# Twenty picked fields in place of sixteen, one-hot blocks between VectorE's products, and a load queue with waits

### What does this kernel compute?

```python
e = jnp.stack([tbl_0[ids[:, 0]], ..., tbl_39[ids[:, 39]]], axis=1)
xi, xj = x[:, idx_i, :], x[:, idx_j, :]
t = jnp.einsum('bpe,pef->bpf', xi, W)
p = jnp.einsum('bpf,bpf->bp', t, xj)
h = p @ dense_w + dense_b
z = (h - mu) * jax.lax.rsqrt(var + LN_EPS) * gamma + beta
h = jnp.concatenate([z, dense_ctx], axis=1)
h = jnp.maximum(h @ W_top1 + b_top1, 0.0)
h = jnp.maximum(h @ W_top2 + b_top2, 0.0)
y = h @ W_top3
```

### Which lines change?

- Fields 3, 5, 7 and 9 (tables of 1,250 rows) are picked as well. Picked chunks are 0, 1, 3, 4 and 6, with 8, 8, 8, 8 and 10 blocks (42, before 32); gathered chunks are 2, 5, 7, 8 and 9 (40 gathers, before 48).
- VectorE makes 26 of the blocks at given places, before a given product each, and ScalarE the other 16. The ring of blocks has 14 places, before 16.
- The row numbers come with the gather's ids in one load. The load queue of SyncE has a new order, and waits at three places until the gathered rows of chunks 2, 5 and 7 have landed.
- The places of ScalarE's copies between its blocks are others, and 22 warm-up matmuls stand at the start, before 34.

```diff
-HOT_FIELDS = [6, 8, 10, 11, 12, 15, 19, 21, 22, 23, 25, 31, 33, 36, 37, 39]
+HOT_FIELDS = [6, 8, 10, 11, 12, 15, 19, 21, 22, 23, 25, 31, 33, 36, 37, 39, 3, 5, 7, 9]
...
-HOT_CHUNKS = (0, 1, 3, 6)
-GATHER_CHUNKS = (2, 4, 5, 7, 8, 9)
-
-HOT_K = {0: 8, 1: 8, 3: 8, 6: 8}
+HOT_CHUNKS = (0, 1, 3, 4, 6)
+GATHER_CHUNKS = (2, 5, 7, 8, 9)
+
+HOT_K = {0: 8, 1: 8, 3: 8, 4: 8, 6: 10}
 
 ONES = [(J, k) for J in HOT_CHUNKS for k in range(HOT_K[J])]
-ONES_RING = 16
-DVE_HOT, ACT_HOT = HOT_CHUNKS[:2], HOT_CHUNKS[2:]
+ONES_RING = 14
+
+DVE_BEFORE = {
+    (0, 0): 0, (0, 1): 0, (0, 2): 0, (0, 3): 0, (0, 4): 0, (0, 5): 0,
+    (1, 0): 0, (1, 1): 0, (1, 2): 0, (1, 4): 2, (1, 5): 2, (1, 6): 2,
+    (3, 0): 4, (3, 2): 4, (3, 4): 4, (3, 6): 6,
+    (4, 0): 7, (4, 2): 8, (4, 3): 9, (4, 5): 10, (4, 6): 10,
+    (6, 0): 16, (6, 2): 18, (6, 4): 19, (6, 6): 20, (6, 8): 21,
+}
+ACT_ONES = [q for q, block in enumerate(ONES) if block not in DVE_BEFORE]
...
 LOADS = [
-    ('idx', 0), ('row_no', 0), ('ids', 0), ('table', 0), ('ids', 3), ('w', 0), ('ids', 1), ('table', 1), ('ident', 0),
-    ('dw', 0), ('table', 3), ('w', 1), ('ids', 6), ('w', 2), ('dw', 1), ('table', 6), ('w', 3), ('dw', 2), ('w', 4),
-    ('dw', 3), ('const', 0),
+    ('idx', 0), ('ids', 0), ('table', 0), ('ids', 1), ('w', 0), ('table', 1), ('dw', 0), ('ids', 3), ('table', 3),
+    ('ident', 0), ('w', 1), ('gathered', 2), ('ids', 4), ('table', 4), ('dw', 1), ('ids', 6), ('w', 2), ('table', 6),
+    ('gathered', 5), ('dw', 2), ('w', 3), ('gathered', 7), ('w', 4), ('dw', 3), ('const', 0),
 ]
...
-_COPY_AFTER = [3, 6, 6, 8, 11, 16, 16, 16, 16, 16]
+_COPY_AFTER = [2, 4, 6, 8, 11, 13, 16, 16, 16, 16]
...
-WARM_START, WARM_STATS, WARM_NORM = 34, 4, 3
+WARM_START, WARM_STATS, WARM_NORM = 22, 4, 3
...
+            elif step == 'gathered':
+                nc.sync.wait_ge(s_x[n], GATHERED)
...
-            for q, (J, k) in enumerate(ONES):
-                if J not in DVE_HOT:
-                    continue
+            def ones(q):
+                J, k = ONES[q]
                 if k == 0:
                     dve.wait_ge(s_hot_ids[J], 16)
                 if q >= ONES_RING:
...
+            dve.wait_ge(s_ids, 16)
             for o, (J, units) in enumerate(OPS):
                 n = len(units)
+                for block, before in DVE_BEFORE.items():
+                    if before == o:
+                        ones(ONES.index(block))
                 if o == 2 * FIRST_BATCH[J]:
                     dve.wait_ge(s_cols, J + 1)
```

More of the change, by code:

```diff
@@ L78 @@
 LOADS = [
-    ('idx', 0), ('row_no', 0), ('ids', 0), ('table', 0), ('ids', 3), ('w', 0), ('ids', 1), ('table', 1), ('ident', 0),
-    ('dw', 0), ('table', 3), ('w', 1), ('ids', 6), ('w', 2), ('dw', 1), ('table', 6), ('w', 3), ('dw', 2), ('w', 4),
-    ('dw', 3), ('const', 0),
-]
-_BLOCKS = [('ones', q) for q, (J, k) in enumerate(ONES) if J in ACT_HOT]
-_COPY_AFTER = [3, 6, 6, 8, 11, 16, 16, 16, 16, 16]
-ACT_STEPS = [step for n in range(len(_BLOCKS) + 1)
-             for step in [('copy', J) for J in range(CHUNKS) if _COPY_AFTER[J] == n] + _BLOCKS[n:n + 1]]
+    ('idx', 0), ('ids', 0), ('table', 0), ('ids', 1), ('w', 0), ('table', 1), ('dw', 0), ('ids', 3), ('table', 3),
+    ('ident', 0), ('w', 1), ('gathered', 2), ('ids', 4), ('table', 4), ('dw', 1), ('ids', 6), ('w', 2), ('table', 6),
+    ('gathered', 5), ('dw', 2), ('w', 3), ('gathered', 7), ('w', 4), ('dw', 3), ('const', 0),
+]
+_COPY_AFTER = [2, 4, 6, 8, 11, 13, 16, 16, 16, 16]
+ACT_STEPS = [step for n in range(len(ACT_ONES) + 1)
+             for step in [('copy', J) for J in range(CHUNKS) if _COPY_AFTER[J] == n] + [('ones', q) for q in ACT_ONES[n:n + 1]]]
 PIECES = {b: [] for b in range(-1, N_BATCH)}
@@ L126, in dlrm_tower @@
         dw = sb("dw", [P, NU * D])
-        idx = sb("idx", [P, len(GATHER_FIELDS) * BT], I32)
+        n_idx = len(GATHER_FIELDS) * BT
+        idx = sb("idx", [P, n_idx + 2 * ROW_BLOCKS], I32)
+        row_no = idx[:, n_idx:].bitcast(F32).rearrange("p (s k) -> p s k", s=2)
         x_rows = sb("x_rows", [P, len(GATHER_CHUNKS), BT, P])
@@ L130, in dlrm_tower @@
         pace = sb("pace", [P, PACE], U16)
-        row_no = sb("row_no", [P, 2, ROW_BLOCKS])
         hot_tbl = sb("hot_tbl", [P, TBL_BLOCKS, E])
@@ L171, in dlrm_tower @@
         s_const = sem("s_const")
-        s_row_no = sem("s_row_no")
         s_hot_ids = {J: sem(f"s_hot_ids{J}") for J in HOT_CHUNKS}
@@ L242, in load @@
                                   dram["hot_ids"][h:h + 1, :].to_broadcast([P, CF * NB])).then_inc(s_hot_ids[n], 16)
-            elif step == 'row_no':
-                nc.sync.dma_start(row_no[:].rearrange("p s k -> p (s k)"), dram["row_no"]).then_inc(s_row_no, 16)
+            elif step == 'gathered':
+                nc.sync.wait_ge(s_x[n], GATHERED)
             elif step == 'ident':
@@ L299, in _ @@
             nc.scalar.activation(no_use[:, :], one[:, :], ACT.Abs)
-            act.wait_ge(s_row_no, 16)
+            act.wait_ge(s_ids, 16)
             made = 0
@@ L310, in _ @@
                 J, k = ONES[n]
-                if k == 0:
+                if made == 0 or ONES[ACT_ONES[made - 1]][0] != J:
                     act.wait_ge(s_hot_ids[J], 16)
@@ L352, in _ @@
             nc.vector.memset(eps[:, :], LN_EPS).then_inc(s_eps, 1)
-            dve.wait_ge(s_row_no, 16)
-            for q, (J, k) in enumerate(ONES):
-                if J not in DVE_HOT:
-                    continue
+            def ones(q):
+                J, k = ONES[q]
                 if k == 0:
@@ L416, in pick @@
                         pe.wait_ge(s_cols, J)
-                if J in DVE_HOT:
-                    pe.wait_ge(s_ones_dve, sum(i in DVE_HOT for i, _ in ONES[:q + 1]))
+                if (J, k) in DVE_BEFORE:
+                    pe.wait_ge(s_ones_dve, sum(block in DVE_BEFORE for block in ONES[:q + 1]))
                 else:
-                    pe.wait_ge(s_ones_act, sum(i in ACT_HOT for i, _ in ONES[:q + 1]))
+                    pe.wait_ge(s_ones_act, ACT_ONES.index(q) + 1)
                 for c in range(CF):
@@ L590 @@
     row_no = np.arange(P * ROW_BLOCKS, dtype=np.float32).reshape(ROW_BLOCKS, P).T
-    row_no = np.concatenate([row_no, -row_no], axis=1)
+    row_no = np.ascontiguousarray(np.concatenate([row_no, -row_no], axis=1))
     sel = np.zeros((P, D), np.float32)
@@ L603 @@
         **{f"tbl_{f}": x[f"tbl_{f}"] for f in GATHER_FIELDS}, "hot_tables": hot_tables,
-        "w": w.reshape(P, -1), "dw": dw, "sel": sel, "sel_t": sel.T, "centre": centre, "row_no": row_no,
+        "w": w.reshape(P, -1), "dw": dw, "sel": sel, "sel_t": sel.T, "centre": centre,
         "gamma": gamma,
@@ L610 @@
     shared = {n: np.ascontiguousarray(a) for n, a in shared.items()}
-    by_core = [{**shared, "ids_in": np.ascontiguousarray(ids[c]),
+    by_core = [{**shared, "ids_in": np.ascontiguousarray(np.concatenate([ids[c], row_no.view(np.int32)], axis=1)),
                 "hot_ids": np.ascontiguousarray(hot_ids[c]), "ctx_in": np.ascontiguousarray(ctx[c])}
```

### Where does the old version spend its time?

How to read it: one execution, slowest core, us unless ns; L and a number is a source line. 1 busy time by engine, 2 the same in 40 slices (tenths; PEclk the granted TensorE clock), 3 DMA queues, 4 the chain that set the end, 5 groups by cost and what they waited for, 6 DMA issues and landing times.

```text
span 122.8 us, 3205 instructions; the slowest of 8 cores (117.7 to 122.8 us)
## 1 busy us (share of the span) xinstructions
PE 106.0 (86%) x1217; PEld 59.9 (49%) x1217; DVE 81.1 (66%) x91; ACT 43.1 (35%) x54; POOL 78.4 (64%) x99
## 2 busy tenths in 40 slices
PE   4957629499999968965999999999999999998694
PEld 4953114165445525323555465455555546546491
DVE  2079999657135839505386995998899599963411
ACT  4006999939208999993001001001000100002212
POOL 0799898988988898889888988998810000000000
PEclk9999999975699996897699999999999999999999
DMA  0899999999710100000001550000000000000000
GB/s 12 148 297 340 337 193 273 323 350 316 259 49 11 21 5 11 11 16 6 11 16 14 95 162 16 8 8 16 11 5 0 5 3 0 5 0 0 0 5 0
DMA packets 5648, 10.31 MB, mean 84 GB/s; under 512 B 2145, under 2 KB 3330, under 8 KB 5506
## 3 DMA queue, kind: packets, MB, share of 16 engines
q1 hardware_dynamic: 4098, 9.32, 25.9%
q0 software_dynamic: 1536, 0.79, 3.8%
HBM read 10.11 MB, written 0.00 MB: 82 GB/s over the span
## 4 chain that ended last, share of the span: by engine, by line
PE 60%; issue 19%; ACT 15%; DMA 2%; DVE 1%; SPq 0%; ACTq 0%; DVEq 0%
PE t_ps L454 26%; PE h_ps L468 18%; ACT hot_ones L317 13%; PE plain_ps L422 8%; DMA row_no<-row_no_dram 2%; PE t_ps L538 2%; ACT x_cols L308 1%; PE plain_ps L434 1%; PE t_ps L506 1%; PE t_ps L499 1%; PE plain_ps L538 1%; PE h_ps L538 1%; PE t_ps L524 1%; ACT hot_ones L321 1%; PE plain_ps L516 0%
## 5 line engine op out<-in xcount | busy, mean ns | idle before, releaser
L374 DVE TENSOR_TENSOR prod<-t_ps,x_cols 128x1024 f32<-128x1024 f32 (+3 forms) x60 | 61.9, 1085 | 25.1 <-PE t_ps L454 15.1
L286 POOL DMA_INDIRECT x_rows<-tbl_dram,idx x48 | 47.9, 997 | 10.7 <-POOL pace L285 7.5
L454 PE MATMUL t_ps<-x_cols,w 32*128 32x256 f32 x420 | 43.5, 428 | 5.8 <-ACT x_cols L308 4.0
L454 PEld LDWEIGHTS t_ps<-x_cols,w 32*128 32x128 f32 x420 | 26.7, 195 | 22.1 <-issue 21.4
L468 PE MATMUL h_ps<-prod,dw 128*16 128x256 f32 x420 | 30.6, 393 | 0.0
L285 POOL MEMSET pace<- 128x640 uint16 x47 | 30.5, 648 | 0.0
L422 PE MATMUL plain_ps<-hot_ones,hot_tbl 128*32 128x256 f32 x256 | 20.8, 430 | 6.0 <-ACT x_cols L308 2.6
L317 ACT ACTIVATE hot_ones<-hot_ids,row_no 128x1024 f32<-128x1024 uint16 x16 | 18.2, 1135 | 7.5 <-PE plain_ps L422 7.5
L308 ACT ACTIVATE x_cols<-plain_ps 128x256 f32<-128x256 f32 x10 | 3.8, 376 | 46.9 <-PE plain_ps L434 31.9
L321 ACT ACTIVATE hot_ones<-hot_ones,one 128x1024 f32<-128x1024 f32 x16 | 18.4, 1149 | 1.5
L362 DVE TENSOR_SCALAR hot_ones<-hot_ids,row_no 128x1024 f32<-128x1024 uint16 x16 | 15.5, 1044 | 5.0 <-DMA hot_ids<-hot_ids_dram 5.0
(11 more groups left out here) (43 smaller groups left out, 23.3 us busy)
## 6 DMA issues: line engine op xcount, KB each, us to landing
hot_tbl<-hot_tables_dram SPq DMA_DIRECT2D x4, 512.0 KB, 6.3
w<-w_dram SPq DMA_DIRECT2D x1, 1216.0 KB
hot_ids<-hot_ids_dram SPq DMA_DIRECT2D x4, 256.0 KB
w<-w_dram SPq DMA_DIRECT2D x1, 832.0 KB
x_rows<-tbl_dram,idx POOLq DMA_INDIRECT x48
dw<-dw_dram SPq DMA_DIRECT2D x1, 592.0 KB
w<-w_dram SPq DMA_DIRECT2D x1, 576.0 KB
w<-w_dram SPq DMA_DIRECT2D x1, 512.0 KB
```

The costliest lines, as they stand in the source:

```text
L286: pool.indirect_dma_start(x_rows[:, n, t, E * c:E * c + E], None, dram[f"tbl_{ORDER[CF * J + c]}"], bass.IndirectOffsetOnAxis(ap=idx[:, at ...
L374: nc.vector.tensor_tensor(prod[:, o % PROD_RING, 0:n, :], slots_of(o), xj, ALU.mult).then_inc(s_prod, 1)
L454: last = nc.tensor.matmul(t_ps[:, o % T_RING, r % 2, slot, :], w[rows, W_BLOCK0[J] + I, :], x_cols[rows, I, :], start=True, stop=True, til ...
```

### What were the times without the change?

| | us |
|---|---|
| time, median of 3 runs | 124.8 (123.71 to 125.37) |
| profiled execution, its own time | 124.36 |
| its span, slowest core (of 117.7 to 122.8) | 122.8 |
| TensorE matmuls busy | 106.0 (86%) |
| VectorE busy | 81.1 (66%) |
| GpSimd busy | 78.4 (64%) |
| ScalarE busy | 43.1 (35%) |
| granted TensorE clock, cores' means | 0.944 to 0.972 |
| chain that ended last: PE, issue, ACT | 60%, 19%, 15% |

### What was predicted before the run?

Until about 60 us embedding rows, not TensorE's work, were taken to bound the kernel. Terms: -3.5 (chunk 1) - 4 (idle time) - 4.5 (clock) + 6.5 (blocks) = -5.5 us, so 119.3 us, range 115.5 to 124.5 us.

### Did it help?

The edit saved 3.7% of the run time.

The changed kernel takes 120.04 us (median of 4 runs, 119.91 to 120.39) beside 124.88 us for the kernel before (4 runs, 123.71 to 125.37): a ratio of 0.963 with a 95% interval of [0.956, 0.970]. The profiled execution took 119.91 us, its slowest core spans 118.4 us, and the others 116.5 to 118.2. In some executions, those of the kernel before above all, one core or several run at a lower granted clock and the time is some per cent longer; the ratios leave these out where others are left, and on the chip of the first four experiments that leaves only 121.57 and 123.20 us of the kernel before, so the ratios there are loose.

The account below looks back on a forecast made before the run.

Parts of the forecast that it names:

- The first stretch is bound by rows of embeddings, not by TensorE; the clock is low there and comes back.: Until about 60 us: 4 us of idle time filled between 20 and 60 us, 4.5 us from a clock nearer 1.0.
- VectorE makes the first sixteen blocks 16.7 us long, so chunk 1 is copied only at 24.2 us; shared, it comes 3.5 us earlier.: Chunks 0 and 1: VectorE makes twelve of the sixteen blocks, at 1.04 us each, so chunk 1 comes 3.5 us earlier.
- Chunk 4 no longer waits for gathered rows.: Chunk 4, now picked, stops waiting for gathered rows; no size of its own was given.
- Eight gathers less bring later chunks early.: GpSimd has 8 fewer gathers, which brings the later chunks' rows early; no size given.
- Ten more blocks cost 6.5 us.: TensorE gets ten more one-hot blocks at 0.65 us each, a loss of 6.5 us.
- The loads held back are in time, as they belong to chunks 5 and later.: Loads waiting behind gathered rows should be in time, belonging to chunks 5 and later; no cost was counted.
- The rival, a VectorE that becomes the limit.: VectorE's 26 blocks limit up to chunk 6; idle time and low clock stay: about 127.8 us; slower by over 2%: 0.11.
- the start (-3.5 for nothing): At the start, sharing chunks 0 and 1 brings chunk 1 earlier, a gain of 3.5 us.
- the clock's term, -4.5: TensorE's granted clock nearer 1.0: at 0.82, forty microseconds lose about 7 us, two thirds expected back, 4.5 us.

Follow-up runs that it names:

- the first four experiments: On the kernel before: sharing alone 123.36 us, earlier copy of chunk 5 alone 122.28; on the changed kernel: chunk 6 by ScalarE 128.94, no load waits 121.88.

### Why was the prediction right, and which of its steps were wrong?

ScalarE has two kinds of work in one fixed order: it makes one-hot blocks, and it copies each chunk's columns to where the other engines read them. The main cause of the gain is this queue. In the kernel before, its copy of chunk 5 stood behind five one-hot blocks of chunk 6, 11.7 us after the copy of chunk 4 on every core, while its input lay ready (for 4.4 us on the slowest core). Moving that one copy ahead of three of these blocks, and nothing else, brought chunk 5 from 54.3 to 49.5 us, the same as the whole change, and took the kernel to 122.28 us, 0.990 [0.983, 0.997] of the kernel before. The rest comes from GpSimd: its last of 48 gathers starts near 89 us, and then holds chunk 9 at 91.6 us. With the copy moved and eight gathers left out at the end the kernel took 119.08 us, 0.957 [0.948, 0.965]. That both limits are there is shown; how the 4.8 us divide between them is not, since by the ratios the copy brings 1.0 of 3.7%, and by the last copy of columns 3.3 of 3.8 us. The change does both, since it picks chunk 4 (40 gathers, the last issued at 78.9 us on the slowest core), and pays for it with ten more blocks on TensorE. In its order of work these need VectorE, which makes 26 of the 42: with the five of chunk 6 given back to ScalarE the changed kernel took 128.94 us.

Point by point:

- *The first stretch is bound by rows of embeddings, not by TensorE; the clock is low there and comes back.* Right. TensorE's idle time between 20 and 60 us fell from 6.3 to 3.7 us (4 had been forecast, 2.6 came), and the clock there went from 0.835 as mean of four windows, a loss of 6.6 us, to 1.00 on the slowest core. But from 10 to 20 us it fell from 1.00 to 0.67, a new loss of 3.3 us, so 3.3 came back net where 4.5 had been forecast. With the single copy moved the clock is also 1.00 from 30 to 100 us, on the slowest core there, so it doesn't take the whole change to raise it.
- *VectorE makes the first sixteen blocks 16.7 us long, so chunk 1 is copied only at 24.2 us; shared, it comes 3.5 us earlier.* The sixteen took 15.5 us, since their lengths overlap a little. On the slowest core TensorE's last matmul for chunk 1 ended at 23.2 us and the copy stood 1.0 us more behind a block of ScalarE's own. With the change the copy came 2.7 us earlier, but the term was worth nothing: at chunk 2 both kernels stand at 27.4 and 27.3 us. In the changed kernel ScalarE copies chunk 2 behind two of its own blocks, exactly 4.85 us after chunk 1 (23.76 and 28.61 us on the slowest core), where it was 2.2 us before. The prediction priced VectorE's part and didn't read the new order of ScalarE's copies.
- *Chunk 4 no longer waits for gathered rows.* This is the step that failed most. In the kernel before it didn't wait for them: the transposes of chunk 4 had no wait on any core, and none when only the sharing of blocks was put into the kernel before, where they came at 39.0 us on core 0. What came last was the ScalarE queue, 7.13 us for three blocks between the copies of chunks 3 and 4 and 11.67 us for five; on the slowest core TensorE then waited 2.56 us for the copy of chunk 5. The idle time was counted rightly and put down to the wrong engine.
- *Eight gathers less bring later chunks early.* Named, but not priced; it is what keeps the gain. With the blocks shared and 48 gathers kept the kernel took 123.36 us, and TensorE waited 3.9 to 7.4 us for rows.
- *Ten more blocks cost 6.5 us.* TensorE's busy time on blocks rose by 4.0 us (20.8 to 24.8). The price was set at the low clock; at 24.8 / 42 = 0.59 us each the ten are 5.9 us, and the 32 others became cheaper by the rest.
- *The loads held back are in time, as they belong to chunks 5 and later.* In time, but for another reason: the first wait also holds back ids, table and dense weights of chunk 4. On no core of the changed kernel did an engine wait for a table or for ids but the very first. And the waits pay: without the three of them the kernel took 121.88 us on its chip, every copy from chunk 3 on about 1.2 us later, since TensorE then waited up to 3.2 us for chunk 2's rows.
- *The rival, a VectorE that becomes the limit.* It was busy 9.66 and 9.94 of 10 us in two windows, yet past 23 us TensorE waited for its products 0.39 us at the longest on any core, and for none of its blocks: it was full without being last.

The sum was -5.5 us and the measured change -4.8 us. Part of that is luck, as the two slowest cores show, whose spans differ by 4.4 us. Here TensorE was idle 2.8 us less (16.8 to 14.0). It was busy 1.6 us less (106.0 to 104.4): 4.0 more on blocks, 4.1 less on the same 840 instructions of product matmuls and reductions (74.1 to 70.0), 1.2 less on twelve fewer warm-up matmuls (6.1 to 4.9), which the prediction didn't price, and the rest small. So the start (-3.5 for nothing) and the idle time were forecast too large, the blocks too dear, and the errors cancelled; only the clock's term, -4.5, is close to what the same instructions gave. The direction and the place, idle time of TensorE before 60 us, were read from the profile; the engine behind it was not.

### What carries over to other kernels?

On an engine that both makes one thing and copies another, look for copies with no idle time before them: if their input was ready, each such copy is late by the work queued ahead of it, and moving it delays that work by the 0.4 us of one copy. Before pricing a change that removes a wait, list for each stage what comes next to last, here a gather stream whose last rows TensorE could use at 91.0 to 91.4 us, against a need near 89.3; a gain larger than that slack is not to be had without moving the second limit too. Follow one marker per stage through all cores: equal steps (11.67 us on eight cores) are a queue's own work, and equal times (91.5 to 91.9 us on eight cores) are a stream that starts at a fixed time.

### What did the runs show of the hardware?

VectorE's one-hot blocks and GpSimd's memsets get in each other's way. Timeline of GpSimd in the changed kernel, core 3, and then of VectorE:

```profile
48.58 0.95 POOL L294 DMA_INDIRECT x_rows<-tbl_dram,idx  x1 [0.17 <-POOL pace L293]
49.52 1.14 POOL L293 MEMSET pace<- 128x640 uint16 x1
50.82 0.98 POOL L294 DMA_INDIRECT x_rows<-tbl_dram,idx  x1 [0.16 <-POOL pace L293]
51.80 0.65 POOL L293 MEMSET pace<- 128x640 uint16 x1
```

```profile
48.92 1.18 DVE L368 TENSOR_SCALAR hot_ones<-hot_ids,idx 128x1024 f32<-128x1024 uint16 x1
50.02 1.00 DVE L384 TENSOR_TENSOR prod<-t_ps,x_cols 128x512 f32<-128x512 f32 x2
50.94 0.74 DVE L368 TENSOR_SCALAR hot_ones<-hot_ids,idx 128x1024 f32<-128x1024 uint16 x1
```

The memset that starts before a block has ended takes 1.14 us, not 0.65, and that block 1.18, not 0.74. The block at 50.94 us, which lies within a gather and meets no memset, takes 0.74, and the gather 0.98 where others take 0.95. By starts one step of the stream is 2.24 us (48.58 to 50.82) where it is 1.76 us in the kernel before from 25 us on. So a block between products that meets a memset also delays the gathers: with the blocks shared in the kernel before, and nothing else changed, the last of 48 gathers issued at 89.7 to 91.3 us, and with VectorE's blocks all at the start at 88.6 to 89.3. The Trainium skill's page "SBUF — State Buffer", section "Who interferes with whom", states that a tensor_scalar in a two-port mode of VectorE and GpSimd's instructions exclude each other on a shared pair of ports, and that whichever starts second is blocked for the other's whole length. The trace agrees that the memset, which starts second, grows, but the block that started 0.6 us ahead of it grew as well, by 0.44 us; whether the blocks run in such a mode, and whether the ports are the cause, no run here isolates. VectorE's products leave the memsets at 0.65 us. The page "Perfetto Trace Analysis" of the Trainium skill, section "GPSIMD Engine Instruction", says to time GpSimd by the spacing of starts and not by reported lengths; here both say nearly the same, 0.49 us more by length and 0.48 by starts.

With the copy of chunk 5 moved and the memset between gathers cut from 640 to 448 columns the kernel took 139.69 us and showed the other thing. With gathers every 1.60 us in place of 1.76, three of eight cores had TensorE pausing between small groups of matmuls until the gathers ended, on one of them with 83 matmuls in ten microseconds at a granted clock of 1.00 where another core had 129. Their spans were 5 to 19 us longer than the slowest of the other five (123.0, 129.4 and 137.1 us against 117.7), while four of these five were done in 113.6 to 114.8 us. A pacing memset that looks like waste can be load-bearing, on some cores and not on others. The cause wasn't looked for further.
